# Gate and up products of the routed experts in three rounded passes, with the expert's weights staged tile by tile

**Profiler page.** How to read it: one execution, slowest core, us unless ns; L and a number is a source line. 1 busy time by engine, 2 the same in 40 slices (tenths; PEclk the granted TensorE clock), 3 DMA queues, 4 the chain that set the end, 5 groups by cost and what they waited for, 6 DMA issues and landing times.

```text
span 356.0 us, 5694 instructions
## 1 busy us (share of the span) xinstructions
PE 338.0 (95%) x1956; PEld 169.3 (48%) x1957; DVE 219.0 (62%) x279; ACT 189.9 (53%) x354; POOL 107.2 (30%) x128
## 2 busy tenths in 40 slices
PE   5899996968999999999999999999999999999994
PEld 2564464423333333333333333335656566666783
DVE  6346589766899999999999985552612121111123
ACT  1284212234788888988888889992222222222200
POOL 6207974321977030060603022223510000000062
PEclk9899999898999999999999999999999999999999
DMA  7833908227273196500031001904111111111035
GB/s 219 251 106 133 177 1 257 90 75 166 52 172 128 21 423 270 179 3 1 2 121 60 4 3 30 413 17 147 31 44 44 44 45 44 53 35 44 15 103 147
DMA packets 19588, 37.12 MB, mean 104 GB/s; under 512 B 4420, under 2 KB 11972, under 8 KB 18404
## 3 DMA queue, kind: packets, MB, share of 16 engines
q1 hardware_dynamic: 15312, 30.03, 27.1%
q0 software_dynamic: 1264, 4.06, 3.8%
q10 hardware_dynamic: 2992, 2.75, 2.6%
HBM read 26.39 MB, written 10.22 MB: 103 GB/s over the span
## 4 chain that ended last, share of the span: by engine, by line
PE 58%; issue 24%; DVE 8%; POOL 4%; DMA 3%; SPq 1%; POOLq 0%; ACT 0%; DVEq 0%
PE ps L1136 21%; PE ps L1144 20%; PE ps L980 6%; PE ps L1043 4%; DVE negmax L616 2%; POOL work L942 2%; SPq L352 1%; PE ps L967 1%; POOL resid L935 1%; DMA work<-sorted_y,dest_i 1%; PE ps L1229 1%; PE ps L1022 1%; DMA resid<-x 1%; DVE den L676 1%; DVE v_ones L600 1%
## 5 line engine op out<-in xcount | busy, mean ns | idle before, releaser
L616 DVE TENSOR_REDUCE negmax<-ps 128x1 f32<-128x1024 f32 x128 | 153.0, 1220 | 26.0 <-PE ps L1043 25.2
L510 ACT ACTIVATE probs<-ps 128x512 f32<-128x512 f32 x172 | 92.1, 600 | 16.8 <-PE ps L1136 13.2
L1136 PE MATMUL ps<-stacks 50*128 50x512 f32 x256 | 89.0, 451 | 3.6 <-DMA stacks<-negmax_turns 3.5
L1043 PE MATMUL ps<-stacks 48*128 48x512 f32 x256 | 86.4, 451 | 0.8 <-DVE negmax L616 0.7
L1136 PEld LDWEIGHTS ps<-stacks 50*128 50x128 f32 x256 | 38.2, 185 | 63.6 <-ACT probs L510 35.7
L1229 PE MATMUL ps<-arena,v_ones 128*128 x120 | 54.1, 593 | 0.0
L1144 PE MATMUL ps<-probs,v_ones 128*32 128x256 f32 (+1 forms) x568 | 51.8, 436 | 0.0
L510 ACT ACTIVATE resid<-ps 128x512 f32<-128x512 f32 x84 | 45.5, 602 | 8.2 <-PE ps L1136 7.3
L741 DVE COPY v_ones<-ps 128x256 f32<-128x256 f32 x15 | 6.4, 425 | 65.7 <-PE ps L1207 65.7
L1043 PEld LDWEIGHTS ps<-stacks 48*128 48x128 f32 x256 | 35.8, 187 | 13.6 <-DVE negmax L616 7.3
L980 PE MATMUL ps<-work 128*128 128x512 f32 x64 | 35.7, 678 | 0.9 <-ACT probs L499 0.9
(11 more groups left out here) (131 smaller groups left out, 316.0 us busy)
## 6 DMA issues: line engine op xcount, KB each, us to landing
arena<-gate_up SPq DMA_DIRECT2D x8, 1024.0 KB, 6.7
arena<-down SPq DMA_DIRECT2D x8, 512.0 KB, 7.8
parts_k<-parts SPq DMA_DIRECT2D x8, 256.0 KB
parts_q<-parts SPq DMA_DIRECT2D x8, 256.0 KB
sorted_x<-den POOLq DMA_DIRECT2D x1, 1920.0 KB, 8.7
tile_x<-sorted_x SPq DMA_DIRECT2D x15, 128.0 KB, 2.0
sorted_y<-probs ACTq DMA_DIRECT2D x15, 128.0 KB, 1.7
stacks<-parts_k SPq DMA_DIRECT2D x6, 256.0 KB, 4.4
```

Of the source, the lines that this page charges most:

```text
L510: nc.scalar.activation(probs_of[step % 3][:, j, :], ps[:, ring_bank(e), :], ACT.Exp, scale=HD ** -0.5).then_inc(ring_read, 1)
L616: nc.vector.tensor_reduce(negmax[:, c, side, 4 * jj + qt:4 * jj + qt + 1], ps[:, 2 + 2 * (i % 2):4 + 2 * (i % 2), :], AX.XY, ALU.max, nega ...
L1043: last = pe.matmul(ps[:, 2 + 2 * (n % 2) + kh, :], q_stack[rows, g, c, jj, qt * P:(qt + 1) * P], k_stack[rows, g, jj, kh * HALF:(kh + 1) * ...
L1136: pe.matmul(ps[:, ring_bank(e), :], k_stack[rows, g, j % SLOTS, kt * P:(kt + 1) * P], q_stack[rows, g, c, j % SLOTS, :], start=True, stop= ...
```

**Timings so far.**

| What | Value |
|---|---|
| Median of 3 runs | 359.62 us (357.94 to 360.06) |
| Profiled execution, its own time | 357.79 us |
| Its span | 356.0 us |
| Mean granted TensorE clock | 0.985 of full speed |
| TensorE busy | 338.0 us (95%) |
| VectorE busy | 219.0 us (62%) |
| ScalarE busy | 189.9 us (53%) |
| GpSimd busy | 107.2 us (30%) |

**Computes.**

```python
# attention (per head): softmax(q k^T / sqrt(16)) v, then an output product
scores = jnp.einsum('bhqd,bhkd->bhqk', q, k) / math.sqrt(HD)
attn = jax.nn.softmax(scores, axis=-1)
...
# feed-forward, E = 8 experts, H = 256, I = 512, TOP_K = 1
logits = x @ router_w.T
top_vals, top_idx = jax.lax.top_k(logits, TOP_K)
scores = jnp.full_like(logits, -jnp.inf)
scores = scores.at[jnp.arange(T)[:, None], top_idx].set(top_vals)
scores = jax.nn.sigmoid(scores)
xr = x[None, :, :] * scores.T[:, :, None]
gate_up = jnp.einsum('eth,ehf->etf', xr, gate_up_proj)
gate, up = jnp.split(gate_up, 2, axis=-1)
routed = jnp.einsum('etf,efh->eth', up * jax.nn.silu(gate), down_proj)
shared = jax.nn.silu(x @ shared_gate_w) * (x @ shared_up_w) @ shared_down_w
...
return x + attention(xn) + shared + routed.sum(axis=0)
```

**Patch.** The gate and up products of a tile are no longer float32 products. The expert's weights are copied, rounded to float32r, to a stage in SBUF (the head, by ScalarE), and the weights less the head are stored beside them (the remainder, by GpSimd for the first 128-deep block and by VectorE for the second). The tile itself is split in the same way by VectorE. TensorE then adds three rounded products, head by head, head by remainder, and remainder by head. The stage holds one tile's weights and lies where the last of the score stacks was. The output bias moves to another place. VectorE's last reciprocal is done in two halves among the first tiles, and the additions of the bias on GpSimd are spread among the first tiles.

Two more orders are changed ahead of the score stage: the rank products stand three steps later on TensorE (and their copy one pair of maxima later on VectorE), and the load of the first row maxima stands ahead of three of the stores in the transfer queue.

```diff
+        staged_r = nc.alloc_sbuf_tensor_at("staged", [P, 2, KH, GU], F32R, offset=arena_at + 4 * E * WEXP)
...
# transfer queue
-            for n in range(4, 7):
+            store_parts(4, 1)
+            negmax_load(0, 0, 0)
+            for n in range(5, 8):
                 store_parts(n, 1)
-            negmax_load(0, 0, 0)
-            store_parts(7, 1)
...
# ScalarE
+            def stage_head(i, k, e):
+                if not isinstance(i, int) or i > 0:
+                    act.wait_ge((tile_k0_used, tile_gu_psum)[k], i)
+                nc.scalar.copy(staged_r[:, 0, k, :], rows_in(e, k)).then_inc(head_staged, 1)
...
-            with act.Fori(2, TILES) as i:
+            with act.Fori(1, TILES - 1) as i:
+                e = expert_of(act, i + 1)
+                stage_head(i + 1, 0, e)
                 evacuate(i)
+                stage_head(i + 1, 1, e)
                 down_out(i - 1)
                 ht_copy(i)
...
# VectorE
+            for n in range(18, 20):
+                row_max(n, 1, n % 16)
             dve.wait_ge(rank_psum, 1)
             nc.vector.tensor_copy(ranks.rearrange("p a t e -> p (a t e)"), ps[:, 7, 0:2 * NT * E]).then_inc(ranks_ready, 1)
-            for n in range(18, AHEAD):
+            for n in range(20, AHEAD):
...
+            def xt_low(i):
+                dve.wait_ge(tile_xt_step, i + 1)
+                nc.vector.tensor_tensor(tile_xt_r[:, 1, :, :], ps[:, turn_bank(i), 0:H].rearrange("p (k t) -> p k t", k=KH), tile_xt,
+                                        ALU.subtract).then_inc(tile_xt_ready, 1)
+            def stage_low(i, e):
+                dve.wait_ge(head_staged, 2 * i + 2)
+                nc.vector.tensor_tensor(staged_r[:, 1, 1, :], rows_in(e, 1), staged[:, 0, 1, :], ALU.subtract).then_inc(low_staged_1, 1)
...
             def routed(i):
+                e = expert_of(dve, i + 1)
                 dve.wait_ge(tile_gu_psum, i + 1)
-                xt_copy(i + 1)
+                xt_head(i + 1)
                 gate_up_product(i)
+                xt_low(i + 1)
+                stage_low(i + 1, e)
...
             routed(0)
-            invert(3)
             token_sum(0)
+            invert_part(0)
+            routed(1)
             token_sum(1)
+            invert_part(1)
...
# GpSimd
+            def stage_low(i):
+                e = expert_of(pool, i)
+                pool.wait_ge(head_staged, 2 * i + 1)
+                nc.gpsimd.tensor_tensor(staged_r[:, 1, 0, :], rows_in(e, 0), staged[:, 0, 0, :], ALU.subtract).then_inc(low_staged_0, 1)
...
# TensorE, before the scores
+            sgu_product(20)
+            sgu_product(21)
+            max_pair(18)
+            pe.wait_ge(v_ready, 16)
+            sgu_product(22)
+            sgu_product(23)
             pe.wait_ge(onehot_ready, 1)
...
             pe.matmul(ps[:, 7, NT * E:2 * NT * E], ones_bf[:, :], onehot_bf, start=True, stop=True).then_inc(rank_psum, 1)
-            sgu_product(20)
-            sgu_product(21)
-            max_pair(18)
-            pe.wait_ge(v_ready, 16)
-            sgu_product(22)
-            sgu_product(23)
             max_pair(20)
...
# TensorE, a tile
-            def gate_up_tile(i, e):
+            def gate_up_tile(i):
                 pe.wait_ge(tile_xt_ready, i + 1)
-                for w in range(2):
-                    for k in range(KH):
-                        last = pe.matmul(ps[:, w, :], tile_xt[:, k, :], weights(e, k * GU + w * F, F),
-                                         start=(k == 0), stop=(k == KH - 1))
-                last.then_inc(tile_gu_psum, 1)
+                for k in range(KH):
+                    pe.wait_ge(head_staged, 2 * i + k + 1)
+                    for w in range(2):
+                        pe.matmul(ps[:, w, :], tile_xt_r[:, 0, k, :], staged_r[:, 0, k, w * F:(w + 1) * F], start=(k == 0), stop=False)
+                    pe.wait_ge((low_staged_0, low_staged_1)[k], i + 1)
+                    for w in range(2):
+                        pe.matmul(ps[:, w, :], tile_xt_r[:, 0, k, :], staged_r[:, 1, k, w * F:(w + 1) * F], start=False, stop=False)
+                    for w in range(2):
+                        last = pe.matmul(ps[:, w, :], tile_xt_r[:, 1, k, :], staged_r[:, 0, k, w * F:(w + 1) * F],
+                                         start=False, stop=(k == KH - 1))
+                    last.then_inc((tile_k0_used, tile_gu_psum)[k], 1)
```

More of the change, by code:

```diff
@@ L121, in build_kernel @@
         v_ones = sb("v_ones", [P, NG, NT, GH, STRIP])
+        probs_at = (nc.sbuf_base + 31) // 32 * 32
         probs = sb("probs", [P, 2, GH, HALF])
@@ L198, in build_kernel @@
         wout = v_words[:, KF * H:KF * H + 2 * H].rearrange("p (g n) -> p g n", g=2)
-        tile_xt = v_words[:, KF * H + 2 * H:][:, 0:H].rearrange("p (k t) -> p k t", k=KH)
+        out_bias = v_words[:, KF * H + 2 * H:][:, 0:H]
         attn = work[:, 4 * T:6 * T].rearrange("p (r t) -> p r t", r=2)
@@ L211, in build_kernel @@
         acc_den = work[:, 0:T].rearrange("p (c n) -> p c n", c=2)
-        out_bias = words(STACKS_AT + (NG - 1) * STACK, H)
+        staged_r = nc.alloc_sbuf_tensor_at("staged", [P, 2, KH, GU], F32R, offset=arena_at + 4 * E * WEXP)
+        staged = staged_r[:, :, :, :].bitcast(F32)
         gathered = xn
@@ L219, in build_kernel @@
         rot_b = [probs_w[:, 2048 + 512 * n:2560 + 512 * n] for n in range(4)]
+        tile_xt_r = nc.alloc_sbuf_tensor_at("tile_xt", [P, 2, KH, P], F32R, offset=probs_at)
+        tile_xt = tile_xt_r[:, 0, :, :].bitcast(F32)
         tile_gate = probs_w[:, 512:1024]
@@ L274, in build_kernel @@
         tile_y_ready, tile_out = sem("tile_y_ready"), sem("tile_out")
+        head_staged, low_staged_0, low_staged_1 = sem("head_staged"), sem("low_staged_0"), sem("low_staged_1")
+        tile_k0_used, tile_xt_step = sem("tile_k0_used"), sem("tile_xt_step")
         gathered_in = [sem(f"gathered_in{t}") for t in range(NT)]
@@ L289, in turn_bank, with expert_of, rows_in @@
             return 5 if isinstance(i, int) and i == 0 else 2
+        def expert_of(eng, i):
+            return eng.value_load(tile_exp_i[0:1, bass.ds(i, 1)], min_val=0, max_val=E - 1)
+        def rows_in(e, k):
+            return exp_w[:, bass.ds(e, 1), k * GU:(k + 1) * GU].rearrange("p o n -> p (o n)")
         block = ctx.enter_context(nc.Block())
@@ L548, in ht_copy @@
                 nc.scalar.copy(tile_ht, ps[:, 3, :].rearrange("p (k t) -> p k t", k=KF)).then_inc(tile_ht_ready, 1)
+            act.wait_ge(exp_low_in, 16 * E)
+            act.wait_ge(exp_high_in, 16 * E)
+            e = expert_of(act, 0)
+            act.wait_ge(ring_read, score_no(2 * NG - 1, NT - 1, GH - 1) + 1)
+            stage_head(0, 0, e)
+            stage_head(0, 1, e)
+            e = expert_of(act, 1)
+            stage_head(1, 0, e)
             evacuate(0)
+            stage_head(1, 1, e)
             ht_copy(0)
-            evacuate(1)
-            down_out(0)
-            ht_copy(1)
-            with act.Fori(2, TILES) as i:
+            with act.Fori(1, TILES - 1) as i:
+                e = expert_of(act, i + 1)
+                stage_head(i + 1, 0, e)
                 evacuate(i)
+                stage_head(i + 1, 1, e)
                 down_out(i - 1)
                 ht_copy(i)
+            evacuate(TILES - 1)
+            down_out(TILES - 2)
+            ht_copy(TILES - 1)
             down_out(TILES - 1)
@@ L681, in invert, with invert_part @@
                 nc.vector.stream_shuffle(rden[:, :], den[:, k, :], [(i + HD) % STRIP for i in range(STRIP)]).then_inc(rden_ready, 1)
+            def invert_part(part):
+                tt = slice(part * H, part * H + H)
+                if part == 0:
+                    dve.wait_ge(den_ready, 4)
+                    dve.wait_ge(attn_ready, 3)
+                nc.vector.reciprocal(den[:, 3, tt], den[:, 3, tt]).then_inc(inverted, 1)
+                if part == 1:
+                    dve.wait_ge(inverted, 5)
+                    nc.vector.memset(wait_slot[:, :], 0.0)
+                    nc.vector.stream_shuffle(rden[:, :], den[:, 3, :], [(i + HD) % STRIP for i in range(STRIP)]).then_inc(rden_ready, 1)
             def maxima(m, c, tiles):
@@ L737, in token_sum, with xt_head @@
                 nc.vector.tensor_tensor(resid[:, t, :], ps[:, 4 if t == 1 else 6 + t % 2, 0:H], resid[:, t, :], ALU.add).then_inc(done, 1)
-            def xt_copy(i):
+            def xt_head(i):
                 dve.wait_ge(tile_turned, i + 1)
-                nc.vector.tensor_copy(tile_xt, ps[:, turn_bank(i), 0:H].rearrange("p (k t) -> p k t", k=KH)).then_inc(tile_xt_ready, 1)
+                nc.vector.tensor_copy(tile_xt_r[:, 0, :, :], ps[:, turn_bank(i), 0:H].rearrange("p (k t) -> p k t", k=KH)).then_inc(tile_xt_step, 1)
+            def xt_low(i):
[5 more added lines that the diff above has]
+                nc.vector.tensor_tensor(staged_r[:, 1, 1, :], rows_in(e, 1), staged[:, 0, 1, :], ALU.subtract).then_inc(low_staged_1, 1)
             def gate_up_product(i):
```

(63 more changed lines are left out.)

**Outcome.** The kernel now needs 3.8% less time.

| | Before | After |
|---|---|---|
| Median | 358.78 us (357.25 to 360.06, 4 runs) | 344.90 us (344.85 to 345.12, 4 runs) |
| Ratio | | 0.9616, 95% interval 0.9572 to 0.9660 |
| Profiled execution, its own time | 357.79 us | 344.85 us |
| Its span | 356.0 us | 343.1 us |

The account below looks back on a forecast made before the run. TensorE was taken to bound the tile loop, before and, barely, after. From 359.6 us, 9 less in the loop, 4.5 less ahead of the scores and 1.5 more for the reciprocal gave about 347.5 us, 342.0 to 352.5 in 8 of 10 cases.

Parts of the forecast that it names:

- 9 us less in the tile loop: Tile loop: twelve rounded products, about 2.8 us, replace 3.43 us of float32 products; 0.6 us less per tile over 15 tiles.
- 4.5 us less ahead of the score stage: Before the scores: the two reorderings recover 4.5 us of 6.2 us TensorE idle time; all behind moves up.
- 1.5 us for a cut reciprocal: First tiles: the reciprocal, now cut in two, may cost 1.5 us once.
- TensorE should still bound, barely: Tile loop: TensorE still sets the round of 5.25 us, just above the tightest staging loop of 4.8 us.
- the way round the stage of the first block: Tile loop: head copy 1.05, remainder 2.4, four products 0.95, handovers some 0.4; 4.8 us together.
- The rival that GpSimd and VectorE slow each other: Tile loop: SBUF reads push the remainder over 4.7 us, round near 7.1, time about 374 us; slower given 0.04.
- VectorE's remainder of the second block: Tile loop staging: VectorE subtracts one 1,024-column block per tile in about 1.25 us.
- Both gaps should mostly close: Before rank products (2.71 us) and first scores (3.45 us): TensorE's idle gaps mostly close, VectorE's maxima keeping part.

**Why the prediction was right in its range, and where a step missed.**

The kernel went from 358.78 to 344.90 us, 0.9616 of before (0.9572 to 0.9660). The prediction was 347.5 us, 342.0 to 352.5, from three terms: 9 us less in the tile loop, 4.5 us less ahead of the score stage, 1.5 us for a cut reciprocal.

**Main cause: the gate and up products were the pace of the tile loop and became shorter.** Three rounded passes need 0.23 us per product of 512 columns, twelve to a tile, some 2.8 us, where the four float32 products took 3.43 us. The round of a tile fell from 5.86 to 5.27 us, and the tile loop from 90.46 to 82.69 us. With the passes alone, the orders ahead of the scores undone, the kernel took 349.4 us (ratio 0.9748, 0.9687 to 0.9808). The 9 us less the 1.5 make 7.5 us; 7.8 were measured in the tile loop. This step was right.

**The reciprocal.** A stall of 1.5 us among the first tiles was forecast. The trace has one, 1.19 us before the third tile's hidden values are turned, and the round around it takes 6.66 us instead of 5.27: 1.4 us. Right in size.

**"TensorE should still bound, barely": a wait was left out.** The prediction gave the way round the stage of the first block as 4.8 us: copy, GpSimd's remainder, four products and 0.4 us of handovers. Copy, remainder and products took what was forecast (1.05, 2.38, 0.93). But the copy does not start when the products have freed the stage. It starts 0.62 or 0.63 us after ScalarE's last evacuation, the time in which ScalarE reads the number of the next expert, and for this reading the prediction had no term. The chain that results, copy, remainder, products, turn, down product, evacuations, reading, takes 10.55 us for two rounds, 5.27 each, against TensorE's own 5.19 us; every other round is some 0.15 us longer than that. The rival that GpSimd and VectorE slow each other came true in part: VectorE's remainder of the second block was given 1.25 us and took 1.97, while GpSimd's kept its 2.37.

This cost little here: with the stage filled for the first tile only the kernel took 342.3 us. But it means that TensorE's time is no longer worth anything by itself in a round. Without the third pass (the tile's remainder by the weights' head), 0.92 us less to do per tile, the kernel took 344.05 us, the same within the error; without the third pass and without the staging it took 330.3 us, with rounds of 4.28 us.

**"Both gaps should mostly close": the step that failed.** TensorE had idled 3.45 us before the first scores, for the load of the maxima, and 2.71 us before the rank products; 4.5 us of the 6.2 were taken for the reorderings. The first gap closed to 0.82 us. The second one moved: VectorE's maxima, which the products placed there wait for, are as late as the rank's inputs were, and TensorE idled 2.21 + 0.34 us in front of them. Moving the load alone gave 353.21 us (ratio 0.9883, 0.9799 to 0.9967) and both reorderings together 353.20 us, against 358.73 of before: the load is all of it that shows. Where the load stood behind three stores in its queue, its issues came at 71.5 us before and come at 58.6 us now.

The 4.5 us themselves lie within what the runs give, for another reason than the one forecast. From the router product to the first tile's turn the changed kernel took 3.24 us less than the kernel before in the profiled executions, 4.39 us less than the kernel with the rounded passes alone, and the medians with and without the load's move lie 5.5 us apart. The clock belongs to this. Behind the gap of 3.45 us, from 78 to 82 us, the kernel before was granted 0.64 of full speed and that with the passes alone 0.50; with the load moved it was 1.00. Of 24 executions with the load moved, 23 had a mean granted clock of 0.983 or more; of 18 without it, 2. How much of the gain is idle time and how much is clock was not separated.

**A term that was not there.** The profiled execution of the changed kernel reached the router product 1.76 us earlier, in a part of the program that the change does not touch. From 8 to 16 us TensorE's granted clock was 0.79 of full speed in the profiled execution before and 1.00 in that after. With both reorderings alone it was 0.79 and with the load alone 1.00; with the passes alone it was 1.00, and without the third pass 0.79. It goes with the execution and not with the edit, and so does not belong to the change. What the change gave in the trace without it is 11.1 us, against 12.0 forecast; the medians lie 13.9 us apart, partly because the profiled execution before was 1.0 us faster than its median. How the rest of the 13.9 divides between the change and this start is left open.

That the sum came within 2.6 us is in part luck. The largest term was read off rows of the same operation in the same kernel and held. The term ahead of the scores counted on two gaps, of which one closed, and not on the clock; the start of the program, 1.76 us earlier in the profiled execution after, had no term.

**What to carry to other kernels.**

When a faster product is paid for with staging on other engines, follow the whole way round the stage, what the staging engine does before each copy and blocked engines included, and compare it with the engine that sets the pace: here 5.27 against 5.19 us a round, so that from then on neither fewer passes nor leaving the staging out shortened a round by even 0.1 us, and both together did by 1 us. A gap on an engine that waits for another closes only if what is put there does not wait for the same engine; moving the rank products moved the gap, while moving a load ahead of stores it did not depend on took 5.5 us off the kernel's median. And cut two traces at common points before explaining a difference: 1.8 us of this one lay where nothing had been changed.

**What the runs showed of the hardware.**

**VectorE and GpSimd block each other on operands in SBUF.** From the timeline after, 248 to 258 us: GpSimd's remainder (L995), VectorE's values and remainders (L798, L789, L794), GpSimd's next addition (L998), and the stall at the end of the chain (L1318).

```profile
248.67 2.37 POOL L995 TENSOR_TENSOR staged<-arena,staged 128x1024 fp32r<-128x1024 f32 x1 [0.22 <-ACT staged L550]
...
249.49 0.67 DVE L798 TENSOR_TENSOR probs<-ps,probs 128x512 f32<-128x512 f32 x1
250.08 0.41 DVE L789 TENSOR_TENSOR tile_xt<-ps,tile_xt 128x256 fp32r<-128x256 f32 x1
250.42 1.71 DVE L794 TENSOR_TENSOR staged<-arena,staged 128x1024 fp32r<-128x1024 f32 x1
...
250.99 1.73 POOL L998 TENSOR_TENSOR resid<-resid,v_ones 128x256 f32<-128x256 f32 x1
...
252.83 0.42 DVE L781 TENSOR_TENSOR resid<-ps,resid 128x256 f32<-128x256 f32 x1 [0.70 <-POOL resid L998]
...
253.17 1.74 DVE L721 RECIPROCAL den<-den 128x256 f32<-128x256 f32 x1
...
257.05 0.75 PE L1318 MATMUL ps<-cst,probs 128*128 128x128 f32 x4 [1.19 <-DVE probs L798]
```

GpSimd ends at 251.04 and VectorE's subtraction, begun at 250.42, at 252.13: 1.09 us after GpSimd. In the round at 281.80 us it is again 1.09 us after, in the kernel with two passes 1.08. So its end follows GpSimd's end and not its own start: until then it stands still. GpSimd's next addition (1.73 us, where one of that size took 0.74 at 241.42) ends 0.59 us after VectorE's subtraction, as if it waited in its turn, and by way of the sum and the reciprocal this makes the stall of the third tile; with the stage filled once there is no such stall. The operations that read one operand from PSUM, 0.67 and 0.41 us under GpSimd's remainder, are not held: with the stage filled once, and GpSimd idle, they take 0.69 and 0.41. The trace agrees with what the Trainium skill says in "SBUF — State Buffer", section "Who interferes with whom": a VectorE instruction with two SBUF inputs contends with a GpSimd instruction that reads SBUF, the port is held for the whole instruction, and with at most one SBUF input there is no contention outside the two-port modes.

**Behind its longer idle times TensorE was granted a lower clock.** Columns: stretch, length, busy us (count), granted clock, share of the transfer engines, GB/s. First the kernel before, then the kernel after.

```profile
8.00:16.00 8.00, 6.13 (x22) 0.79 0.99 297
...
60.00:64.00 4.00, 2.78 (x6) 0.76 0.48 134
...
78.00:82.00 4.00, 3.82 (x10) 0.64 0.47 135
```

```profile
8.00:16.00 8.00, 6.47 (x28) 1.00 0.95 303
...
60.00:64.00 4.00, 3.31 (x6) 0.53 0.23 66
...
78.00:82.00 4.00, 3.07 (x12) 1.00 0.97 194
```

After the idle 2.21 us that end at 60.35, the changed kernel was granted 0.53 of the clock, mostly the lower of its two levels, 1.2 GHz; the four shared-expert products at 62.63 took 3.80 us, where four of the same kind took 2.11 at 67.38. So the gap that only moved costs more than its idle time, before and after the change. Behind the 3.45 us that end at 78.18 the kernel before was granted 0.64; in the changed kernel, where 0.82 us of that gap are left (they end at 74.68), it was 1.00 from 74 to 82 us. In the Trainium skill, "TensorE: Matmul & The Clock Gate", section "What's actually happening", the low clock is the default and activity releases it; the trace agrees, with 1.00 granted throughout the tile loop.
